# Attention norms: seed of the reciprocal roots by logarithm and exponential on ScalarE, one Newton step on VectorE

### Which function is being tuned?

```python
EPS = 1e-06
SCALE = 1.0 / np.sqrt(HD).astype(np.float32)          # HD = 128

def _rms_norm(x, w):
    v = jnp.mean(jnp.square(x.astype(jnp.float32)), axis=-1, keepdims=True)
    return (w * (x.astype(jnp.float32) * jax.lax.rsqrt(v + EPS))).astype(x.dtype)
...
q = _rms_norm(q, q_norm_w).transpose(0, 2, 1, 3)
k = _rms_norm(k, k_norm_w).transpose(0, 2, 1, 3)
q = _rope(q, draft_position_ids)
k = _rope(k, full_position_ids)
scores = jnp.einsum('bhqd,bhkd->bhqk', q, k) * SCALE
```

### What does the change do?

ScalarE now makes the seed of the roots: after the last squares of a unit it forms mean + 1e-6, takes its logarithm, and the exponential of -0.5 times that. VectorE does a single Newton iteration of three instructions, all at step 7 (at step 1 for unit 1), where it had an addition, two seed instructions, nine Newton instructions and a scaling in three parts. The factor SCALE is moved into the query's norm weights, once, in an earlier stage. The roots have two buffers instead of one.

```diff
+            link(dve.tensor_scalar(qw[:, :], qw[:, :], SCALE, None, ALU.mult))
             link(dve.tensor_scalar(nqw[:, :], qw[:, ROT:HD], -1.0, None, ALU.mult))
...
+            def seed(n):
+
+                act.wait_ge(m.sq_done, 3 * n + 3)
+                at_least(act, m.rstd_ready, n)
+                act.activation(nw_v[:, :], ssq[:, :], ACT.Identity, bias=nw_eps[:, 0:1], scale=1.0 / HD).then_inc(m.mean_ready, 1)
+                act.wait_ge(m.mean_ready, n + 1)
+                act.activation(nw_ln[:, :], nw_v[:, :], ACT.Ln).then_inc(m.log_ready, 1)
+                act.wait_ge(m.log_ready, n + 1)
+                at_least(act, m.scaled, 3 * (n - 1))
+                act.activation(nw_y[n % 2][:, :], nw_ln[:, :], ACT.Exp, scale=-0.5).then_inc(m.seed_ready, 1)
...
             for j in range(3):
                 copy_projected(0, j)
                 squares_of(0, j)
+            seed(0)
...
                 if t > 0 and projected(u, t - 1) is not None:
                     squares_of(u + 2, projected(u, t - 1))
+                    if projected(u, t - 1) == 2:
+                        seed(u + 2)
                 if T == 0:
                     copy_projected(1, 2)
                     squares_of(1, 2)
+                    seed(1)
...
-            def newton(n, part):
-
-                count = [NEWTON * n + (0, 6, 9)[part]]
-
-                def step(ins):
-                    count[0] += 1
-                    ins.then_inc(m.newton_step, 1)
-                    dve.wait_ge(m.newton_step, count[0])
-                if part == 0:
-                    dve.wait_ge(m.sq_done, 3 * n + 3)
-                    at_least(dve, m.scaled, 3 * n)
-                    step(dve.tensor_scalar(nw_v[:, :], ssq[:, :], 1.0 / HD, 1e-6, ALU.mult, ALU.add))
-                    newton_seed(dve, step, nw_y[:, :], nw_v[:, :])
-                newton_iteration(dve, step, nw_y[:, :], nw_v[:, :], nw_t[:, :])
-                if part == 2:
-                    dve.tensor_scalar(nw_y[:, TPB:ROWS], nw_y[:, TPB:ROWS], SCALE, None, ALU.mult).then_inc(m.rstd_ready, 1)
+            def newton(n):
+
+                y = nw_y[n % 2][:, :]
+                dve.wait_ge(m.seed_ready, n + 1)
+                dve.tensor_tensor(nw_t[:, :], y, y, ALU.mult).then_inc(m.newton_step, 1)
+                dve.wait_ge(m.newton_step, NEWTON * n + 1)
+                dve.scalar_tensor_tensor(nw_t[:, :], nw_t[:, :], -0.5, nw_v[:, :], ALU.mult, ALU.mult).then_inc(m.newton_step, 1)
+                dve.wait_ge(m.newton_step, NEWTON * n + 2)
+                dve.scalar_tensor_tensor(y, nw_t[:, :], 1.5, y, ALU.add, ALU.mult).then_inc(m.rstd_ready, 1)
...
                 if t == 7 and u + 2 < UNITS:
-                    newton(u + 2, 0)
-                if u == 0 and t in (1, 2):
-                    newton(1, t - 1)
-                    if t == 2:
-                        newton(1, 2)
-                if t in (0, 1) and 0 < u < UNITS - 1:
-                    newton(u + 1, t + 1)
+                    newton(u + 2)
+                if T == 1:
+                    newton(1)
```

More of the change, by code:

```diff
@@ L743, in stage_c @@
         ssq = sb("ssq", [P, ROWS], F32)
-        nw_v, nw_t, nw_y = sb("nw_v", [P, ROWS], F32), sb("nw_t", [P, ROWS], F32), sb("nw_y", [P, ROWS], F32)
+        nw_v, nw_t = sb("nw_v", [P, ROWS], F32), sb("nw_t", [P, ROWS], F32)
+        nw_y = [sb(f"nw_y{p}", [P, ROWS], F32) for p in range(2)]
+        nw_ln, nw_eps = sb("nw_ln", [P, ROWS], F32), sb("nw_eps", [P, 1], F32)
         rope_c, rope_s = sb("rope_c", [P, 4, HD], F32), sb("rope_s", [P, 4, HD], F32)
@@ L770, in stage_c @@
         m.sq_done, m.newton_step, m.rstd_ready = sem("t_sq_done"), sem("t_newton_step"), sem("t_rstd_ready")
+        m.mean_ready, m.log_ready, m.seed_ready = sem("t_mean_ready"), sem("t_log_ready"), sem("t_seed_ready")
         m.rope_step, m.roped, m.scaled, m.turned = sem("t_rope_step"), sem("t_roped"), sem("t_scaled"), sem("t_turned")
@@ L778, in stage_c @@
         PASSES = ((0, 0), (0, 1), (1, 0))
-        NEWTON = 1 + 2 + 3 * 3
+        NEWTON = 2
         ALL = UNITS * TILES
@@ L1043, in _ @@
             z_high(0)
+            act.wait_ge(blank_ready, 1)
             for j in range(3):
@@ L1223, in _ @@
             z_low(0)
-            for part in range(3):
-                newton(0, part)
+            newton(0)
             for j in range(3):
@@ L1301, in scale @@
                 lo, hi = (0, TPB) if j == 0 else (TPB + REP * (j - 1), TPB + REP * j)
-                pool.tensor_tensor(roped_x[j][:, :, :], roped_x[j][:, :, :], nw_y[:, lo:hi].unsqueeze(2).to_broadcast([P, hi - lo, HD]), ALU.mult)\
+                pool.tensor_tensor(roped_x[j][:, :, :], roped_x[j][:, :, :], nw_y[n % 2][:, lo:hi].unsqueeze(2).to_broadcast([P, hi - lo, HD]), ALU.mult)\
                     .then_inc(m.scaled, 1)
@@ L1309, in values_lo @@
                 pool.tensor_tensor(V[n % 2][1][:, TPB:4, :], raw_kv[n % 2][:, :, HD:2 * HD], V[n % 2][0][:, TPB:4, :].bitcast(F32), ALU.subtract).then_inc(m.v_lo, 1)
+            pool.memset(nw_eps[:, :], 1e-6)
             pool.memset(blank[:, 0:D], 0.0)
```

### What did one profiled run look like?

How to read it: one execution, slowest core, us unless ns; L and a number is a source line. 1 busy time by engine, 2 the same in 40 slices (tenths; PEclk the granted TensorE clock), 3 DMA queues, 4 the chain that set the end, 5 groups by cost and what they waited for, 6 DMA issues and landing times. The chain is left out here.

```text
span 913.5 us, 13212 instructions
## 1 busy us (share of the span) xinstructions
PE 689.7 (75%) x3670; PEld 556.0 (61%) x3670; DVE 625.2 (68%) x1430; ACT 423.3 (46%) x1168; POOL 401.8 (44%) x446
## 2 busy tenths in 40 slices
PE   1027784989880578899888999889999877758995
PEld 1024433767660456677777777777777765547994
DVE  5978532322233368988999889998888995756755
ACT  1003373222220366676656776667677651524431
POOL 1300762332327667665556655455565320350440
PEclk8557797999995789999989999999999997888998
DMA  8364494897949522422244232333302212251423
GB/s 347 135 239 164 167 354 178 267 296 252 307 155 345 192 81 104 142 88 81 97 150 150 81 108 69 125 127 128 123 19 100 85 46 100 72 182 37 115 65 128
DMA packets 70260, 137.05 MB, mean 150 GB/s; under 512 B 6941, under 2 KB 49711, under 8 KB 68528
## 3 DMA queue, kind: packets, MB, share of 16 engines
q1 hardware_dynamic: 62000, 120.06, 38.0%
q0 software_dynamic: 4944, 12.61, 3.8%
q10 hardware_dynamic: 3248, 3.56, 1.2%
HBM read 92.26 MB, written 44.87 MB: 150 GB/s over the span
## 5 line engine op out<-in xcount | busy, mean ns | idle before, releaser
L1019 ACT ACTIVATE prob<-score_bank,neg_max 128x512 f32<-128x512 f32 x128 | 87.6, 685 | 36.8 <-DVE neg_max L1189 35.8
L1189 DVE TENSOR_REDUCE neg_max<-score_bank 128x1 f32<-128x512 f32 x128 | 87.3, 682 | 7.8 <-PE score_bank L902 7.7
L1302 POOL TENSOR_TENSOR roped<-roped,nw_y 128x512 f32<-128x512 f32 (+1 forms) x48 | 43.0, 911 | 100.5 <-DVE nw_y L1100 100.5
L910 PE MATMUL prob_bank<-ident,prob 128*128 128x128 f32 x512 | 77.4, 274 | 4.9 <-DVE probT1l L1195 2.5
L910 PEld LDWEIGHTS prob_bank<-ident,prob 128*128 128x128 f32 x512 | 64.4, 142 | 23.3 <-issue 6.5
L707 DVE TENSOR_TENSOR ehid<-eup,egate 128x256 f32<-128x256 f32 x32 | 13.6, 425 | 82.2 <-ACT egate L686 82.2
L1290 POOL TENSOR_TENSOR rope_c<-raw_q,cos_q 128x512 f32<-128x512 f32 x32 | 41.8, 1306 | 58.9 <-PE pt_bank L893 54.7
L1218 DVE SCALAR_TENSOR_TENSOR X<-out_bank,inv,X 128x256 f32<-128x256 f32 x128 | 61.4, 480 | 6.2 <-PE out_bank L935 4.0
L656 PE MATMUL eup<-exT,w 128*128 128x256 f32 x256 | 64.5, 397 | 0.8 <-ACT exT L683 0.6
L362 POOL DMA_INDIRECT xbuf<-b_h,b_send x32 | 35.2, 1099 | 60.4 <-DVE b_send L503 51.0
L1294 POOL TENSOR_TENSOR roped<-rope_c,rope_s 128x512 f32<-128x512 f32 (+1 forms) x48 | 53.2, 1108 | 3.8
(11 more groups left out here) (473 smaller groups left out, 2191.6 us busy)
## 6 DMA issues: line engine op xcount, KB each, us to landing
arena<-wparts SPq DMA_DIRECT2D x16, 1536.0 KB, 6.9
c_wo<-wparts SPq DMA_DIRECT2D x16, 1024.0 KB, 5.4
wparts<-b_parts SPq DMA_DIRECT2D x16, 640.0 KB, 3.3
xbuf<-zeros SPq DMA_DIRECT2D x8, 1024.0 KB, 16.1
w<-in_w SPq DMA_DIRECT2D x32, 256.0 KB, 3.8
ex<-xbuf SPq DMA_DIRECT2D x32, 256.0 KB, 4.2
ybuf<-ey SPq DMA_DIRECT2D x32, 256.0 KB, 3.1
wall<-in_attention_w SPq DMA_DIRECT2D x4, 1280.0 KB, 11.0
```

The lines of the kernel that those rows point to most:

```text
L910: ins = pe.transpose(prob_bank[T % 2][:, c * P:(c + 1) * P], prob[T % 4][:, c * P:(c + 1) * P], k.ident[:, :])
L1019: act.activation(prob[T % 4][:, :], score_bank[T % 2][:, :], ACT.Exp, bias=neg_max[:, i:i + 1], accum_out=total[:, i:i + 1]).then_inc(m.ex ...
L1189: dve.tensor_reduce(neg_max[:, T % RING:T % RING + 1], score_bank[T % 2][:, :], AX, ALU.max, negate=True).then_inc(m.bias_ready, 1)
L1302: pool.tensor_tensor(roped_x[j][:, :, :], roped_x[j][:, :, :], nw_y[:, lo:hi].unsqueeze(2).to_broadcast([P, hi - lo, HD]), ALU.mult)\
```

### How fast was the old version?

| | |
|---|---|
| median of 3 runs | 911.75 us (911.71 to 914.25) |
| profiled execution, its own time | 915.32 us |
| span of the profile | 913.5 us |
| mean granted TensorE clock | 0.895 |
| busy over the span | PE 689.7, DVE 625.2, ACT 423.3, POOL 401.8 us |
| 520 to 550 us (in the attention), busy of 30 us | PE 28.06, DVE 24.36, ACT 21.57, POOL 18.18 |
| 580 to 610 us (in the attention), busy of 30 us | PE 25.86, DVE 27.89, ACT 19.82, POOL 14.27 |
| 305 to 321 us (its start), busy of 16 us | PE 7.50, DVE 7.98, ACT 7.39, POOL 14.69 |

### Faster or slower?

The edit cost 3.4% of the run time.

The changed kernel takes 945.3 us (median of 4 runs, 943.88 to 946.46), the kernel before 913.0 us beside it: ratio 1.0338, 95% interval 1.0299 to 1.0376. The profiled execution spans 942.5 us, 29.0 us more than before.

What follows compares the result with a forecast made beforehand. TensorE's list was taken to set the attention's pace where its slices are full, VectorE's where it also prepares the next batch. Gains of 21 + 2 us less 14 us of new waits gave 9 us gained: 903 us, range 888 to 917.

Steps and rivals of the forecast that it cites:

- VectorE is relieved; at most 21 us of TensorE's waits and 2 us at the start are gained: Attention: VectorE saves some 2.8 us per unit, 45 in all; time gained at most 21.4 us, plus 2 at start.
- If logarithm and exponential are served by different tables, each unit loads two, a block of 3.4 us: ScalarE's list in the attention: two table loads and three activations, 2.6 + 0.8 us, ahead of an exponential TensorE wants.
- ScalarE has 8.4 of 30 us idle, so much is absorbed; 1 us per unit, 14 us in all: Attention: ScalarE's idle time covers much of the seed's block, leaving a new wait of 1 us per unit, 14 in all.
- 21 + 2 - 14: Whole kernel: TensorE's waits and the start gained, minus the new wait behind the seed, 9 us gained.
- The way to the other side that was named, 921 us: Attention: a third of the block absorbed, TensorE waits 2.3 us in 14 units, 32 us against 23 gained; 921 us.
- The case with one table: ScalarE in the attention: one table serves logarithm and exponential, so no new wait arises and the time is 889 us.

### Why was the prediction wrong?

It forecast 903 us, a gain of 9 us, and the kernel takes 945.3 us, 32 us more than before. The main cause is the two table loads per unit, one ahead of the logarithm and one ahead of the exponential: 32 loads of 1.28 us. With one table that serves both functions loaded once, and all else of the change kept, the kernel took 885.0 us, so the loads cost 60.3 us.

- **"VectorE is relieved; at most 21 us of TensorE's waits and 2 us at the start are gained": right in kind, too small, and lost in the real kernel.** With the short work of VectorE alone and no seed on ScalarE (each root a constant) the kernel took 881.9 us, a gain of 31 us. TensorE's wait for the low part of the turned probabilities fell from 15.3 to 4.1 us there. The bound left out the clock: its mean over the attention rose from 0.98 to 1.00, and 2% of that stage of some 405 us is 8 us, an estimate. At the start TensorE's one long wait for the scaled rows fell only from 7.0 to 5.8 us, in this kernel and in the changed one.
- **"If logarithm and exponential are served by different tables, each unit loads two, a block of 3.4 us": right.** The trace has two loads in each of 16 units, and a block of 3.3 us (557.33 to 560.67 us). The Trainium skill (ScalarE: Activation LUTs, "What ACT_TABLE_LOAD costs") adds a drain of about 1.4 us to each switch; this trace doesn't show one: the load starts 0.02 us after the activation ahead of it ends, and the logarithm 0.01 us after its load.
- **"ScalarE has 8.4 of 30 us idle, so much is absorbed; 1 us per unit, 14 us in all": this is the step that failed.** The idle time is an average over the steps of the attention, each of which makes the scores of one tile. The block was put in the step with four squares, ahead of the next unit's first exponential, which empties the score bank that TensorE wants next. In the kernel before this exponential ended at 521.64 us and the scores began at 521.78 us, so there was nothing to absorb with. In the changed kernel TensorE waits 3.50 us in one unit followed in the trace, and 49.9 us in 14 units. With the same seed and loads one step later in ScalarE's list, behind that exponential, the block cost a wait of 1.8 us and the kernel took 910.3 us: the spot, not ScalarE's sum of work, decides. (VectorE's iteration moved with it; but with VectorE's old roots in their old place the same block at the first spot made TensorE wait as long, 49.7 us.)
- **Left out: what an empty wait does to TensorE's clock.** Behind the wait the granted clock was 0.80, then 0.50 (1.2 GHz), then 0.85 in stretches of 2 us, and 13 of the 14 waits were followed by a stretch at 0.50. With 12 matmuls of no use in each wait the clock stayed at 1.00, the scores began no sooner, and the kernel took 924.7 us: 20.6 us of the loss is the clock. The other 924.7 - 885.0 = 39.7 us is for the most part the loads themselves, hardly any of them covered: in these 14 units they last 28 x 1.283 = 35.9 us, and with one table TensorE's waits at the spot behind the seed fall by 35.0 us, from 49.9 to 14.9. The rest lies with the first two units' loads and the scatter between runs.
- **"21 + 2 - 14": gain and cost don't add.** With the seed and its loads added to the kernel before, VectorE's roots kept whole, the kernel took 949.5 us, and TensorE's old wait for VectorE was down from 15.3 to 0.5 us, hidden behind the new one. So beside the seed VectorE's relief was worth 949.5 - 945.3 = 4 us of its 31.
- **The way to the other side that was named, 921 us,** had the right mechanism, with a third of the block absorbed and no lower clock. None was absorbed. The case with one table, put at 889 us, came out at 885.0 us, near in part by luck: VectorE's part gained 31 us and not 23, and "no new wait" was not so, as 14.9 us of waits stood at that spot, where the kernel before had 3.9.

The measured 32 us are then, taken in this order: 31 us of gain for VectorE's part, 3 us lost on the three activations, 60 us lost on the loads, of which some 40 us are the loads and some 20 us the clock.

### What carries over to other kernels?

Before a new function goes into a loop of ScalarE, count the table loads that it brings there, and if a table holds all functions of the loop, load that one by hand ahead of it: here this alone turned a loss of 32 us into a gain of 28 us. Price a block in an engine's list by the idle time of that very step, read from the timeline as the end of the instruction behind it against the start of what waits for that one, not by the engine's idle share. And a wait of several us on TensorE costs more than itself where the clock falls behind it: here 20.6 us over 14 waits.

### What did the runs show of the hardware that was not expected?

- Of TensorE's 14 waits of about 3.6 us, 13 were followed by a stretch at 0.50 of full clock. Of the 13 of 1.4 to 2.3 us in the kernel with the later seed, three were, and the mean over the attention was 0.98, as before. Matmuls of no use in the wait bought 20.6 us.
- Loading the other table costs 1.283 us each time, 32 times in one run, whichever of the two it was, and the next activation starts within 0.02 us.
- The addition of epsilon, 128x10 on VectorE, took 0.16 to 1.68 us in the kernel before, in the median 0.94; with the seed added on ScalarE and VectorE's list unchanged the same instruction took 0.16 us in the median. In the kernel before, each of the 13 long ones (0.38 us and more) ended 0.02 to 0.06 us after an instruction that GpSimd was running; the three of 0.16 to 0.17 us met no such instruction, or only the last 0.07 us of one. So the length isn't that of its form, and goes with what GpSimd does beside it; that this is the cause wasn't tried.
